# Two of the 72 features of each unit made by GpSimd instead of VectorE

### Which function is being tuned?

```python
x = x + _L0_conv_ref(_gn(x))                       # 5x5 blur
x = x + _L1_conv_ref(_gn(x), L1_conv_weight)
# inside the second:  out[n, f, i, j] = -sum over c, kh, kw of |patch - w|
def per_out(wk):
    return -jnp.sum(jnp.abs(pr - wk[None, :, None]), axis=1)
```

### What does the change do?

Features (tap 2, channel 0) and (tap 6, channel 0) of each unit are made by GpSimd, as max(min(q, 127), w), into a buffer of its own. That buffer takes the room of one of the three buffers of ScalarE. VectorE makes 52 features of a unit instead of 54. GpSimd runs the features and the scalar chains of the preparation in one order, which its program fixes. TensorE takes the features in the order of before.

```diff
-D_SLOTS, A_SLOTS = 4, 3
+D_SLOTS, A_SLOTS = 4, 2
+POOL_AT = ((2, 0), (6, 0))
+N_P = len(POOL_AT)
+D_UNIT = 9 * N_D - N_P
...
+        feat_p = sb("feat_p", [P, 1, FEAT], BF16)
         feat_a = sb("feat_a", [P, A_SLOTS, FEAT], BF16)
...
+            def feature(k, parity, half, u, n):
+
+                tap, f = POOL_AT[n]
+                wcol = (2 * half + u) * (FU * TAPS) + f * TAPS + tap
+                source = parity * XT + (tap // 3) * QP
+                wait_counted(pool, feat_p_free, (4 * k + 2 * half + u) * N_P + n + 1)
+                nc.gpsimd.tensor_scalar(feat_p[:, 0, :], xt[:, source:source + FEAT], QMAX,
+                                        qw[:, wcol:wcol + 1], ALU.min, ALU.max).then_inc(feat_p_ready, 1)
...
+            def iteration(k, parity, half, prep):
+                g = 2 * k + half + AHEAD
+                if prep:
+                    reflect(g)
+                    spread_part(g, False)
+                feature(k, parity, half, 0, 0)
+                if prep:
+                    coefs_part(g, False)
+                feature(k, parity, half, 0, 1)
+                feature(k, parity, half, 1, 0)
+                if prep:
+                    spread_part(g, True)
+                feature(k, parity, half, 1, 1)
+                if prep:
+                    coefs_part(g, True)
...
-                            if MAKERS[f] == "D":
-                                dve.wait_ge(feat_d_free, made + tap * N_D + d + 1)
+                            if MAKERS[f] == "D" and (tap, f) not in POOL_AT:
+                                dve.wait_ge(feat_d_free, made + n_made + 1)
+                                n_made += 1
...
+                            if (tap, f) in POOL_AT:
+                                pe.wait_ge(feat_p_ready, p_made + POOL_AT.index((tap, f)) + 1)
+                                sum_feature(f, tap, 0, feat_p, feat_p_free)
+                            elif MAKERS[f] == "D":
+                                pe.wait_ge(feat_d_ready, d_made + n_made + 1)
+                                n_made += 1
                                 sum_feature(f, tap, d_turn % D_SLOTS, feat_d, feat_d_free)
```

More of the change, by code:

```diff
@@ L189, in build @@
         feat_d_free, feat_a_free = sem("feat_d_free"), sem("feat_a_free")
+        feat_p_ready, feat_p_free = sem("feat_p_ready"), sem("feat_p_free")
         sums_free = sem("sums_free")
@@ L377, in _ @@
             per_group = 2 * n_spread + n_first + n_second
-            def prep(g):
-                reflect(g)
[L381 to L393, removed]
@@ L395, in _ @@
-            pool.wait_ge(cst_loaded, 16)
-            with pool.Fori(0, N_GROUPS) as g:
-                prep(g)
+            def feature(k, parity, half, u, n):
[5 more added lines that the diff above has]
+                                        qw[:, wcol:wcol + 1], ALU.min, ALU.max).then_inc(feat_p_ready, 1)
@@ new lines, in spread_part, with coefs_part @@
+            def spread_part(g, second_part):
+                at = g * per_group + (n_spread + n_first if second_part else 0)
+                wait_counted(pool, part_stats, 2 * g + (2 if second_part else 1))
+                wait_counted(pool, sum_copied, 4 * g + (3 if second_part else 1))
+                chain(at, spread, spread_ready)
+            def coefs_part(g, second_part):
+                at = g * per_group + (2 * n_spread + n_first if second_part else n_spread)
+                wait_counted(pool, sum_copied, 4 * g + (4 if second_part else 2))
+                chain(at, second if second_part else first, coefs_ready)
@@ new lines, in _ @@
+            pool.wait_ge(cst_loaded, 16)
+            with pool.Fori(0, AHEAD) as g:
+                reflect(g)
+                for second_part in (False, True):
+                    spread_part(g, second_part)
+                    coefs_part(g, second_part)
+            pool.wait_ge(neg_ready, 1)
+            def iteration(k, parity, half, prep):
[13 more added lines that the diff above has]
+                    coefs_part(g, True)
@@ new lines, in chunk @@
+            def chunk(k, parity, prep):
+                wait_counted(pool, xt_loaded, 64 * k + 64)
+                for half in range(2):
+                    iteration(k, parity, half, prep)
+            with_prep = (N_GROUPS - AHEAD) // 2
+            assert with_prep % 2 == 1
+            with pool.Fori(0, with_prep // 2) as pair:
+                chunk(2 * pair, 0, True)
+                chunk(2 * pair + 1, 1, True)
+            chunk(with_prep - 1, 0, True)
+            chunk(with_prep, 1, False)
@@ L399, in _ @@
+            with pool.Fori((with_prep + 1) // 2, N_CHUNKS // 2) as pair:
+                chunk(2 * pair, 0, False)
+                chunk(2 * pair + 1, 1, False)
         @block.scalar
@@ L564, in iteration @@
                     unit = 4 * k + 2 * half + u
-                    made = dve.snap(unit * (TAPS * N_D))
+                    made = dve.snap(unit * D_UNIT)
+                    n_made = 0
                     wcol = dve.snap((2 * half + u) * (FU * TAPS))
@@ L604, in _ @@
             pe.sem_inc(feat_a_free, A_SLOTS)
+            pe.sem_inc(feat_p_free, 1)
             pe.wait_ge(cst_loaded, 16)
@@ L680, in iteration @@
                     unit = 4 * k + 2 * half + u
-                    d_made = pe.snap(unit * (TAPS * N_D))
+                    d_made = pe.snap(unit * D_UNIT)
+                    p_made = pe.snap(unit * N_P)
+                    n_made = 0
                     a_made = pe.snap(unit * (TAPS * N_A))
@@ L686, in iteration @@
                         for f in range(FU):
-                            if MAKERS[f] == "D":
-                                pe.wait_ge(feat_d_ready, d_made + tap * N_D + d + 1)
+                            if (tap, f) in POOL_AT:
[4 more added lines that the diff above has]
+                                n_made += 1
                                 sum_feature(f, tap, d_turn % D_SLOTS, feat_d, feat_d_free)
```

### What did one profiled run look like?

The page is one execution under the profiler, slowest core; times in us unless marked ns, Lnnn a source line. Parts: engine busy times, 40 slices in busy tenths (PEclk is TensorE's granted clock), DMA queues, the critical chain, the costliest instruction groups (busy, mean ns, idle before and its releaser), DMA issues.

```text
span 38615.3 us, 805221 instructions
## 1 busy us (share of the span) xinstructions
PE 27173.0 (70%) x345094; PEld 10739.9 (28%) x345094; DVE 33571.7 (87%) x17045; ACT 33625.3 (87%) x5266; POOL 10757.4 (28%) x4228
## 2 busy tenths in 40 slices
PE   5577777777777777777777777777777777766666
PEld 2222222222222222222222222222222222222222
DVE  1288898888889888888988888898888889899999
ACT  1289888888988888898888889898888989899999
POOL 1133333323333333333333233333333333300000
PEclk7799999999999999999999999999999999999999
DMA  1111111111111111111111111111111111111010
GB/s 61 56 35 42 38 38 42 37 39 37 41 35 40 42 34 41 36 40 38 37 42 37 39 40 39 36 39 42 34 41 37 39 39 36 42 27 24 22 24 18
DMA packets 542137, 1452.68 MB, mean 38 GB/s; under 512 B 54496, under 2 KB 186080, under 8 KB 464736
## 3 DMA queue, kind: packets, MB, share of 16 engines
q1 hardware_dynamic: 538464, 1395.50, 13.5%
HBM read 691.70 MB, written 672.14 MB: 35 GB/s over the span
## 4 chain that ended last, share of the span: by engine, by line
PE 36%; POOL 27%; DVE 18%; issue 13%; ACT 4%; DVEq 1%; DMA 1%; POOLq 0%; SPq 0%; ACTq 0%
PE sums L656 20%; DVE feat_d L572 15%; PE blurred L637 12%; POOL sp L358 11%; POOL sp L359 8%; POOL sp L360 6%; ACT feat_a L433 4%; PE blurred L641 3%; DVE res L543 1%; DVE stats L502 1%; POOL sp L364 1%; PE sums L665 0%; DMA xin<-x 0%; POOL centre L371 0%; DVEq L571 0%
## 5 line engine op out<-in xcount | busy, mean ns | idle before, releaser
L572 DVE TENSOR_SCALAR feat_d<-xt,qw 128x8224 bf16 x13824 | 31550.6, 2353 | 2944.4 <-PE sums L656 2464.5
L433 ACT ACTIVATE feat_a<-xt,neg_qw 128x8224 bf16 x4608 | 32552.1, 7156 | 732.2 <-PE sums L656 704.2
L656 PE MATMUL sums<-feat_d,sel 128*32 128x512 bf16 x221184 | 14901.4, 400 | 6854.7 <-DVE feat_d L572 5249.8
L656 PEld LDWEIGHTS sums<-feat_d,sel 128*32 128x32 bf16 x221184 | 5388.5, 100 | 16246.8 <-DVE feat_d L572 8998.7
L656 PE MATMUL sums<-feat_a,sel 128*32 128x512 bf16 x73728 | 5097.4, 398 | 2316.1 <-ACT feat_a L433 2306.7
L364 POOL TENSOR_TENSOR sp<-stats,moment 128x1 f32<-128x1 f32 x256 | 468.6, 1831 | 19228.7 <-DVE moment L522 19228.7
L637 PE MATMUL blurred<-xin,cst 128*128 128x512 f32 x8192 | 4309.5, 650 | 1478.4 <-POOL centre L362 1478.4
L358 POOL TENSOR_SCALAR sp<-sp 128x1 f32<-128x1 f32 x768 | 4136.3, 5386 | 160.8 <-POOL sp L360 105.8
L656 PEld LDWEIGHTS sums<-feat_a,sel 128*32 128x32 bf16 x73728 | 1974.3, 100 | 4740.3 <-ACT feat_a L433 2793.8
L360 POOL TENSOR_SCALAR sp<-sp 128x1 f32<-128x1 f32 x768 | 2428.1, 3162 | 162.0 <-POOL sp L358 162.0
L637 PEld LDWEIGHTS blurred<-xin,cst 128*128 128x128 f32 x8192 | 1473.3, 199 | 3496.3 <-issue 3496.3
(11 more groups left out here) (46 smaller groups left out, 2454.7 us busy)
## 6 DMA issues: line engine op xcount, KB each, us to landing
xin<-x SPq DMA_DIRECT2D x129, 2048.0 KB, 9.5
x_scratch<-xin SPq DMA_DIRECT2D x128, 2048.0 KB, 7.5
res<-x_scratch SPq DMA_DIRECT2D x1024, 256.0 KB, 4.7
out<-res SPq DMA_DIRECT2D x1024, 256.0 KB, 4.0
xt<-q_scratch SPq DMA_DIRECT2D x256, 578.2 KB, 8.6
q_scratch<-q_int SPq DMA_DIRECT2D x256, 514.0 KB, 10.9
halo<-xin SPq DMA_DIRECT2D x2560, 12.0 KB
cst<-consts SPq DMA_DIRECT2D x1, 980.0 KB, 5.4
```

Source lines behind the costliest of these rows:

```text
L433: nc.scalar.activation(feat_a[:, turn % A_SLOTS, :], xt[:, bass.ds(source + (tap // 3) * QP, FEAT)], ACT.Abs, bias=neg_qw[:, bass.ds(wcol ...
L572: nc.vector.tensor_scalar(feat_d[:, turn % D_SLOTS, :], xt[:, bass.ds(source + (tap // 3) * QP, FEAT)], qw[:, bass.ds(wcol + f * TAPS + ta ...
L656: ins = nc.tensor.matmul(sums[32 * j:32 * j + 32, r * W:(r + 1) * W], sel[:, f, :], feat[:, slot, at:at + W], start=(tap == 0 and f == 0), ...
```

### What were the times without the change?

| | value |
|---|---|
| time, median of 3 runs | 38616.92 us (38608.36 to 38619.42) |
| time of the profiled execution | 38617.15 us |
| its span | 38615.3 us |
| VectorE busy | 33571.7 us (87%) |
| ScalarE busy | 33625.3 us (87%) |
| TensorE busy | 27173.0 us (70%) |
| GpSimd busy | 10757.4 us (28%) |
| VectorE features, count and busy time | 13824, 31550.6 us |
| ScalarE features, count and busy time | 4608, 32552.1 us |

### What happened to the run time?

Change in run time: +5.7%.

The changed kernel takes 40812.78 us (median; 40804.32 to 40831.73) against 38617.99 us before (the median with one more run than in the table above): a ratio of 1.057, 95% interval 1.0551 to 1.0588.

What follows compares the result with a forecast made beforehand. ScalarE's 127 us bounds units without preparation; with GpSimd stopping VectorE, VectorE's 165 us would. Losses of 1.4 ms there and 7.6 ms with preparation made 47.6 ms; half the GpSimd time, about 42. Likeliest 47000 us, range 41500 to 50000.

Steps and rivals of the forecast that it cites:

- VectorE stands still: In every unit, VectorE was expected to stop for the whole of each GpSimd feature, two per unit.
- The rival that it named, GpSimd slipping through without stopping VectorE: Preparation iterations lose two times 4.5 us and the time falls to about 37700 us; faster by over 0.2%: 0.10.
- taking work from VectorE gains nothing in the last 36 units: In the last 36 units ScalarE never waits: its 18 features fill 127 us, VectorE's work makes 125 us.
- the 9 us that were the most it could be: In iterations with preparation, the removal takes 4.5 us from VectorE in each unit, two times per iteration.
- 26 us of VectorE's idle time in an iteration: In a 294 us iteration with preparation, VectorE was said to have 26 us of idle time behind TensorE.
- the length of a GpSimd feature: For 8224 columns, estimated at 22 us from 2.75 ns per column of a 128x384 instruction, perhaps as little as 10.
- The sum: VectorE's unit: 125 - 4.5 + 44 = 165 us, 38 above 127, so 1.4 ms; preparation 110 x 69 = 7.6 ms.
- 10 us of an iteration fall into idle time: With preparation an iteration gains 79 us of VectorE work, of which perhaps 10 fall into today's idle time.
- the time at which the feature is ready: TensorE's wait for GpSimd's features has no term in the forecast, which adds up VectorE time only.
- GpSimd starved: In the last 36 units, the forecast has no term for GpSimd being held off by VectorE's stream.

### Why the prediction missed its size, and what it had right

The main cause of the slowdown of 2195 us has two parts. The larger, 1397 us, is that two of the four GpSimd features of an iteration stood in GpSimd's order behind a part of a scalar chain, and TensorE waited for them. The other, 1267 us, is that VectorE's features stand still while GpSimd makes one. GpSimd and VectorE shut each other out: where VectorE's features followed each other without a gap, GpSimd's did not start. Each part was isolated in turn, by taking one thing more away from the changed kernel:

- From the changed kernel's 40812.78 us, moving two features in four out of the scalar chains in GpSimd's order gave 39416.1 us: 1397 us were the place in the order.
- With TensorE summing a constant tile and waiting for no GpSimd feature as well, 39173.73 us: 242 us were waits in the last 36 units.
- With GpSimd's features left out as well, 37906.44 us: 1267 us were VectorE standing still, less what fell into its idle time. With GpSimd's instructions cut to half their columns, 504 of the 1267 us were left.
- The kernel before takes 38617.99 us: the removal of 512 VectorE features is worth 712 us.

1397 + 242 + 1267 - 712 us make the 2195 us, but for rounding. The split holds for this sequence of edits: taken away first, in the order of the changed kernel, TensorE's waiting was worth 666 us, and the place in the order 973 us after it.

Point by point:

- **Right: VectorE stands still.** The prediction inferred from one-column GpSimd instructions that waited for VectorE (342 ns alone, 6208 ns between features) that VectorE would wait for GpSimd too. It does: ten VectorE features that began just after a GpSimd feature took 28.91 us instead of 22.7, and the first of them alone 8.47. The rival that it named, GpSimd slipping through without stopping VectorE, did not come; its about 37700 us were 38617 - 110 x 9 = 37627 us.

- **Right: taking work from VectorE gains nothing in the last 36 units.** With two features removed and GpSimd idle, ScalarE still made 256 features in 1800 us, as before. With preparation an iteration fell by 6.3 us, below the 9 us that were the most it could be. One reading there was rough: of the 26 us of VectorE's idle time in an iteration that were put down to TensorE, 2136.8 of 2554.4 us are TensorE's, or 21.6 us.

- **Wrong: the length of a GpSimd feature, the term that carried the sum.** It was put at 22 us, by 2.75 ns per column of an instruction over 384 float32 columns, and at no less than 10, for which no row was given. It measured 7.11 us, 0.86 ns per column. The slope came from another instruction, with another type and another operation, and was carried over twenty times its width. The Trainium skill, page "GPSIMD Engine Reference", section "Elementwise — side-by-side cycle accounting", gives 1.03 cycles per element for short bodies, which at the page's clock of 1.2 GHz is an estimate of 7.06 us; the trace agrees with 7.11.

- **What that does to the sum.** The sum took VectorE's 125 us of a unit, less 4.5 for the two features taken away, plus the length of two GpSimd features, and set that against the 127 us that ScalarE needs for its 18 features of a unit; with preparation it let 10 us of an iteration fall into idle time. So it came to 47.6 ms. With 7.1 us in place of 22, it gives 125 - 4.5 + 14.2 = 134.7 us for a unit without preparation (36 x 7.7 = 0.28 ms) and 19.4 - 10 = 9.4 us for an iteration (110 x 9.4 = 1.03 ms): 39.9 ms, against 40.8 measured. The remaining 0.9 ms are a term that the sum left at nothing (the next point). A length put too high and a wait left out ran opposite ways, and that the miss was no larger is in part luck.

- **Wrong: the time at which the feature is ready, a term put at nothing.** The sum counted only VectorE's time and no wait of TensorE. In GpSimd's order the first and fourth feature of an iteration came after a part of a scalar chain, and that part waits for a sum that VectorE copies a few steps before TensorE needs the feature. In the trace of the changed kernel the chain part began at 16012.00 us and the feature at 16021.05, and TensorE waited 13.26 us for it:

```profile
16012.00 2.13 POOL L369 TENSOR_TENSOR sp<-stats,moment 128x1 f32<-128x1 f32 x1 [27.99 <-DVE moment L567]
16014.35 6.60 POOL L364 TENSOR_SCALAR sp<-sp,stats 128x1 f32<-128x1 f32 x1 [0.22 <-POOL sp L369]
16021.05 9.11 POOL L390 TENSOR_SCALAR feat_p<-xt,qw 128x8224 bf16<-128x8224 bf16 x1
...
16030.21 1.90 PE L704 MATMUL sums<-feat_p,sel 128*32 128x512 bf16 x16 [13.26 <-POOL feat_p L390]
```

From 4000 to 33000 us it waited so 187 times, 1974 us in all, or 10.6 us each. Most of this lateness is again VectorE holding GpSimd off: the three GpSimd instructions took 2.13, 6.60 and 9.11 us, and where VectorE was out of the way they took 0.19, 0.34 and 7.11 us, so by this estimate 10 us of the 13.26. The line for the 0.34 us, from the kernel before, 0 to 1500 us:

```profile
L359 POOL TENSOR_SCALAR sp<-sp,stats 128x1 f32<-128x1 f32 x31 | 10.6, 340 | 6.7 <-POOL sp L364 6.7
```

The feature then held up the rest of the chain as well. With two of the four features moved ahead of their chains, TensorE waited for none from 4000 to 33000 us.

- **Missing from the sum too: GpSimd starved.** In the last 36 units VectorE's stream left GpSimd no gap until VectorE's buffers were full. There one of the two features of a unit took 64 us (GpSimd, then VectorE):

```profile
38063.95 64.35 POOL L390 TENSOR_SCALAR feat_p<-xt,qw 128x8224 bf16<-128x8224 bf16 x1 [65.52 <-PE sums L704]
38130.48 7.11 POOL L390 TENSOR_SCALAR feat_p<-xt,qw 128x8224 bf16<-128x8224 bf16 x1 [2.17 <-PE sums L704]
```

```profile
38041.74 79.59 DVE L619 TENSOR_SCALAR feat_d<-xt,qw 128x8224 bf16 x35 [2.55 <-PE sums L704]
38131.95 19.14 DVE L619 TENSOR_SCALAR feat_d<-xt,qw 128x8224 bf16 x6 [10.63 <-PE sums L704]
```

VectorE runs 35 features at 79.59/35 = 2.27 us, undisturbed, until 38121.33, when its buffers are full because TensorE waits for the GpSimd feature. Then GpSimd needs 7.0 us, to 38128.30, and VectorE has been idle for 10.63 us when it goes on. The next GpSimd feature begins just before VectorE does, and VectorE's six features take 19.14 us instead of 13.6. A unit took 139 us so, and 1800 x 18/246 = 132 us when TensorE waited for no GpSimd feature.

- **Not the cause: ScalarE's third buffer.** ScalarE's idle time behind TensorE grew from 704 to 3814 us, but the kernel before with two buffers took 38617.15 us, no more than with three, while that idle time grew there too, from 634 to 1577 us between 4000 and 33000 us. So the idle time alone tells of no loss. Beside GpSimd's features a third buffer was not tried.

The clock granted to TensorE went from 0.909 to 0.864 of full speed, but the fastest of these kernels, the one without GpSimd's features, has 0.892 and not the highest; TensorE waits in all of them, and no part of the loss is put down to it; no run isolates it.

### What carries over to other kernels?

Work given to GpSimd beside a VectorE that streams such features is not free: here 512 GpSimd features of 7.11 us, 3.6 ms in all, cost 1.27 ms even with the better order and no wait. So count the whole GpSimd instruction as VectorE time, less the gaps of VectorE into which it falls, and ask in each stage whether such a gap exists at all. A producer with one buffer belongs as early in its engine's program as its buffer allows, ahead of chains that wait for late results; here moving two features in four was worth 1397 us. Price a wide instruction from a wide one of the same form, and where no row has one, widen the range.

### What did the runs show of the hardware that was not expected?

A GpSimd feature of 8224 bf16 columns took 7.11 us and one of 4112 columns 3.69 us: 0.83 ns for a column more, three times less than the slope of the 384-column float32 instruction (1.25 us).

One-column GpSimd instructions got in between two VectorE features within 2.1 to 6.6 us, while an 8224-column one waited 57 us, through some 25 features, and began only when VectorE went idle. In the iterations with preparation the 8224-column one also got in when VectorE ran a one-column copy between two features: it was issued at 16227.28 us, VectorE's copy came at 16231.71, and 7.0 us later GpSimd was done. A GpSimd feature of 4112 columns fared no better than the whole one: in the last units, with TensorE summing a constant tile in its place, it took up to 72.2 us from its issue to its end. The Trainium skill, page "SBUF — State Buffer", section "Who interferes with whom", says that where a VectorE instruction uses the ports that it shares with GpSimd, whoever issues first has them for the whole instruction and the other blocks; the trace agrees for VectorE held by GpSimd, but GpSimd waited for far more than the one VectorE instruction under way. Why a one-column instruction gets in and a wide one does not was not tried.
